# Adjacency loads of a graph attention layer: runs of 8192 bytes per partition in place of two of 4096

## The diff under test

The source view of the adjacency is now made of rows cut into `RUNS` = 4 pieces of 2048 int32 (8192 bytes), and a unit is 32 rows by four pieces: each partition receives one run of 8192 bytes, written to the same 8192 bytes of `adj_raw`. A load is still 1 MiB and 32 whole rows, and there are still 256. Since each partition now belongs to one row, `pack_blk` is 32 columns wide with four partitions to a column, and a unit's two `pack_w` blocks are its 32 rows, with exponents two apart by piece and a factor of 2 for the second half. Sizes of `pack_w`, of the matmuls and of the words do not change.

```diff
--- before.py
+++ after.py
@@ -49,8 +49,9 @@
     KC = D // P
     TILES = N // P
     WORDS = N // BITS
-    ROWS_STEP = P // BITS
     UT = BITS // UNITS
+    RUNS = BITS // UT
+    ROWS_UNIT = P // RUNS
     BANKS = WORDS // 512
     CANDS = 64
     SEG = WORDS // (CANDS // 8)
@@ -120,7 +121,7 @@
         eps_col = sb("eps_col", [P, 1])
         pack_w = sb("pack_w", [P, BITS, P], BF16)
         pack_i = sb("pack_i", [P, 1], I32)
-        pack_blk = sb("pack_blk", [P, ROWS_STEP])
+        pack_blk = sb("pack_blk", [P, ROWS_UNIT])
         ones_row = sb("ones_row", [2, P], BF16)
         place = sb("place", [2, WORDS], BF16)
         place_hi = sb("place_hi", [2, WORDS], BF16)
@@ -280,7 +281,7 @@
         ps_eT = ps_words0[:, 512:512 + H * P].rearrange("p (h m) -> p h m", h=H)
 
 
-        adj_v = adj.rearrange("(T u s n) (m e) -> T u (n m) s e", u=UNITS, s=UT, n=ROWS_STEP, m=BITS)
+        adj_v = adj.rearrange("(T u n) (m e) -> T u (n m) e", u=UNITS, n=ROWS_UNIT, m=RUNS)
         x_v = x.rearrange("(g i p) d -> g p i d", i=LOAD, p=P)
         table_v = table.rearrange("(g i p) d -> g p i d", i=LOAD, p=P)
         out_v = out.rearrange("(t p) d -> t p d", p=P)
@@ -306,7 +307,7 @@
                     n = UNITS * t + u
                     if n >= HELD:
                         sp.wait_ge(s_adj_used, n - HELD + 1)
-                    sp.dma_start(adj_raw[:, n % HELD], adj_v[t, u]).then_inc(s_adj_in[n % HELD], 16)
+                    sp.dma_start(adj_raw[:, n % HELD].rearrange("p s e -> p (s e)"), adj_v[t, u]).then_inc(s_adj_in[n % HELD], 16)
 
             load_x(0)
             for dst, src in ((uv_row[:, 0, :], weight_u.rearrange("h d o -> o (h d)")),
@@ -620,14 +621,14 @@
             const(pool.iota(place[:], [[0, WORDS // 256], [1, 256]], base=0, channel_multiplier=0, **ramp))
             const(pool.iota(place_hi[:], [[256, WORDS // 256], [0, 256]], base=0, channel_multiplier=0, **ramp))
             pool.wait_ge(s_pool_const, const.n)
-            const(pool.affine_select(pack_blk[:], pack_blk[:], [[-BITS, ROWS_STEP]], ALU.is_ge, 0.0, base=0,
+            const(pool.affine_select(pack_blk[:], pack_blk[:], [[-RUNS, ROWS_UNIT]], ALU.is_ge, 0.0, base=0,
                                      channel_multiplier=1))
 
             const(pool.affine_select(place[:], place[:], [[0, WORDS]], ALU.is_ge, 0.0, base=0, channel_multiplier=-1))
             const(pool.affine_select(place_hi[:], place_hi[:], [[0, WORDS]], ALU.is_ge, 0.0, base=-1,
                                      channel_multiplier=1))
             pool.wait_ge(s_pool_const, const.n)
-            const(pool.affine_select(pack_blk[:], pack_blk[:], [[BITS, ROWS_STEP]], ALU.is_ge, 0.0, base=BITS - 1,
+            const(pool.affine_select(pack_blk[:], pack_blk[:], [[RUNS, ROWS_UNIT]], ALU.is_ge, 0.0, base=RUNS - 1,
                                      channel_multiplier=-1))
             const(pool.tensor_tensor(place[:], place[:], place_hi[:], ALU.add))
             const(pool.memset(ident[:], 0.0))
@@ -703,15 +704,16 @@
             dve.wait_ge(s_pool_const, 14)
             dve.wait_ge(s_dve_const, 7)
             v.tensor_tensor(bit_mask[:], bit_one[:], bit_ramp[:], ALU.logical_shift_left)
-            n = step(v.tensor_single_scalar(pack_i[:], pack_i[:], BITS - 1, ALU.bitwise_and))
+            n = step(v.tensor_single_scalar(pack_i[:], pack_i[:], RUNS - 1, ALU.bitwise_and))
             after(n)
-            n = step(v.tensor_single_scalar(pack_i[:], pack_i[:], 127 + 9 + WORDS.bit_length() - 1, ALU.add))
+            n = step(v.tensor_scalar(pack_i[:], pack_i[:], UT, 127 + 9 + WORDS.bit_length() - 1, ALU.mult, ALU.add))
             after(n)
             n = step(v.tensor_single_scalar(pack_i[:], pack_i[:], 23, ALU.logical_shift_left))
             after(n)
-            for s in range(BITS):
-                last = v.tensor_scalar(pack_w[:, s, s * ROWS_STEP:(s + 1) * ROWS_STEP], pack_blk[:],
-                                       pack_i[:].bitcast(F32)[:, 0:1], None, ALU.mult)
+            for u in range(UNITS):
+                for s in range(UT):
+                    last = v.tensor_scalar(pack_w[:, u * UT + s, u * ROWS_UNIT:(u + 1) * ROWS_UNIT], pack_blk[:],
+                                           pack_i[:].bitcast(F32)[:, 0:1], float(2 ** s), ALU.mult, ALU.mult)
             const(last)
             dve.wait_ge(s_pool_const, POOL_CONSTS)
             const(v.scalar_tensor_tensor(minus_mid[:], ident[:], -0.5, before[:], ALU.mult, ALU.subtract))
```

## What the kernel has to compute

```python
h = maximum(layernorm(x), 0)                       # 8192 x 256
support = (h @ weight)                             # 4 heads of 64
f1 = support . weight_u ;  f2 = support . weight_v # per node and head
scores = leaky_relu(f1[None, :] + f2[:, None], 0.2) * adj
attn   = softmax of scores over the nonzero entries of each row
out = x + attn @ support + bias + h @ proj_w.T + proj_b
```

## The kernel as it stood

| what | value |
|---|---|
| median of three runs | 918.21 us |
| the profiled execution, its own time | 915.82 us |
| its span, first to last instruction | 914.1 us |
| mean granted TensorE clock | 0.867 |
| bytes moved by DMA | 329.84 MB, 361 GB/s over the span |

### Its profile

How to read it: one execution, slowest core, us unless ns; L and a number is a source line. 1 busy time by engine, 2 the same in 40 slices (tenths; PEclk the granted TensorE clock), 3 DMA queues, 4 the chain that set the end, 5 groups by cost and what they waited for, 6 DMA issues and landing times.

```text
span 914.1 us, 11345 instructions
## 1 busy us (share of the span) xinstructions
PE 730.2 (80%) x3015; PEld 441.9 (48%) x3015; DVE 650.9 (71%) x2785; ACT 128.6 (14%) x478; POOL 531.6 (58%) x602
## 2 busy tenths in 40 slices
PE   2979999999567878787877888787877888777854
PEld 0656666666324435454543545344443545445533
DVE  4557566666258886786879678696978779697774
ACT  0223332223110100000110000010100001110010
POOL 4434555455377765766566676666666666676350
PEclk9989999999869878788898879797887889788776
DMA  9999999999999999999999999999999999999220
GB/s 299 406 396 389 401 406 409 406 404 409 367 366 392 396 398 390 365 384 387 373 388 385 398 365 390 394 362 397 329 399 382 379 385 389 397 369 397 102 61 21
DMA packets 115393, 329.84 MB, mean 361 GB/s; under 512 B 13472, under 2 KB 40274, under 8 KB 115328
## 3 DMA queue, kind: packets, MB, share of 16 engines
q1 hardware_dynamic: 79232, 277.89, 78.6%
q0 software_dynamic: 18432, 34.30, 10.9%
q10 hardware_dynamic: 17664, 16.91, 5.3%
HBM read 328.99 MB, written 16.91 MB: 378 GB/s over the span
## 4 chain that ended last, share of the span: by engine, by line
DMA 33%; PE 31%; DVE 28%; issue 3%; POOL 3%; ACT 2%; POOLq 0%; SPq 0%; DVEq 0%; ACTq 0%
DMA adj_raw<-in_adj 23%; PE ps_agg L441 8%; PE ps_words L380 8%; DMA att<-in_x 8%; DVE att L881 6%; PE ps_two L380 5%; PE ps_two L361 3%; PE ps_agg L361 3%; DVE cand L737 3%; DVE out_tile L893 3%; PE ps_score L425 2%; DMA att<-support_table,idx 1%; DVE stats L771 1%; DMA support_table<-att 1%; DVE onehotT L825 1%
## 5 line engine op out<-in xcount | busy, mean ns | idle before, releaser
L666 POOL DMA_INDIRECT att<-support_table,idx x384 | 417.4, 1087 | 238.7 <-issue 104.1
L380 PE MATMUL ps_words<-adj_raw,pack_w 128*128 128x512 fp8e4 x640 | 190.7, 436 | 35.7 <-DMA adj_raw<-in_adj 35.7
L441 PE MATMUL ps_agg<-att,ident 128*128 128x260 f32 x640 | 182.6, 440 | 15.2 <-DVE att L881 15.2
L441 PEld LDWEIGHTS ps_agg<-att,ident 128*128 128x128 f32 x640 | 139.3, 224 | 50.6 <-issue 26.1
L380 PE MATMUL ps_two<-adj_raw,pack_w 128*128 128x512 fp8e4 x384 | 122.2, 467 | 30.1 <-DMA adj_raw<-in_adj 30.1
L380 PEld LDWEIGHTS ps_words<-adj_raw,pack_w 128*128 128x128 bf16 x640 | 63.2, 108 | 138.7 <-DMA adj_raw<-in_adj 50.8
L881 DVE TENSOR_TENSOR att<-att 128x1536 f32<-128x1536 f32 x64 | 109.5, 1750 | 0.6 <-ACT att L575 0.6
L737 DVE MAX8 cand<-ps_words 128x8 f32<-128x128 f32 x320 | 67.1, 281 | 38.5 <-PE ps_words L380 38.5
L380 PEld LDWEIGHTS ps_two<-adj_raw,pack_w 128*128 128x128 bf16 x384 | 39.5, 115 | 99.0 <-DMA adj_raw<-in_adj 44.7
L657 POOL COPY record<-att 128x8 f32<-128x8 f32 x64 | 13.7, 214 | 120.3 <-ACT att L517 120.3
L815 DVE TENSOR_SCALAR edge_slot<-edge_rec,edge_at 128x2 f32<-128x2 f32 (+1 forms) x34 | 8.3, 244 | 85.9 <-ACT edge_rec L569 85.9
(11 more groups left out here) (126 smaller groups left out, 832.5 us busy)
## 6 DMA issues: line engine op xcount, KB each, us to landing
adj_raw<-in_adj SPq DMA_DIRECT2D x256, 1024.0 KB, 15.2
support_table<-att ACTq DMA_DIRECT2D x16, 520.0 KB, 10.8
att<-in_x SPq DMA_DIRECT2D x16, 512.0 KB, 7.9
out<-out_tile ACTq DMA_DIRECT2D x64, 128.0 KB, 6.5
att<-support_table,idx POOLq DMA_INDIRECT x384
w_all<-in_proj_wT SPq DMA_DIRECT2D x2, 128.0 KB, 5.9
w_all<-in_weight SPq DMA_DIRECT2D x2, 128.0 KB, 6.3
uv_row<-in_weight_u SPq DMA_DIRECT2D x1, 128.0 KB, 3.8
```

Of the source, the lines that this page charges most:

```text
L380: mm = nc.tensor.matmul(ps_words[buffer_of(t)][:, k * 512:(k + 1) * 512], pack_w[:, u * UT + s, :], adj_low[:, n % HELD, s, k * 512:(k + 1 ...
L441: mm = nc.tensor.matmul(ps_agg[:, b, 0:ROW], ident[:] if k < OWN else onehotT[:, g % RING, b], gathered[:, g % RING, b, k], start=(k == 0) ...
L666: pool.indirect_dma_start(gathered[:, g % RING, b, k, :], None, table, bass.IndirectOffsetOnAxis(idx[:, g % RING, b, k:k + 1], 0), bounds_ ...
```

## A guess before measuring

Stage one was taken as bound by TensorE and x loads, stage two by adjacency load legs alternating with 25 us of computation. Gains of 5.8 us less 2 made 3.8 us: 914.0 us, range 904 to 926.

## On the chip

Run time went down by 1.0%.

The changed kernel takes 907.91 us (median of four runs, 907.27 to 910.52) against 917.5 us for the kernel before on the same occasions (915.63 to 918.34). The ratio is 0.9897 with a 95% interval of 0.9878 to 0.9916: 9.6 us faster. I had forecast 914.0 us in a range of 904 to 926, so the direction held, and the gain is more than twice the 4.2 us that I gave it.

What follows compares the result with a forecast made beforehand.

Steps and rivals of the forecast that it cites:

- The packets and their fixed cost: SyncE queue: 32768 fewer packets, each with a fixed cost of 7.4 ns, so loads take 2.2% less.
- the two lines: Lines through packet times of the SyncE and ScalarE queues, whole span and 100 to 230 us: intercepts 5.9 and 8.9 ns.
- nothing changes: Rival, adjacency loads: runs still cut to 4096 bytes, or overlap hides the fixed cost; 918 give or take 2, chance 0.22.
- What lies on the path, stage two: Aggregation stage: the chain's 14 adjacency load legs, 207 us in all, shorten by 2.2%, a gain of 4.6 us.
- the other 25 us of each cycle: Stage two: PE, VectorE and PE work between load legs, claimed not to depend on the loads and to hide their gain.
- the thin 4 us: Stage two, 448 to 452 us: 289 GB/s at share 0.91, taken to show the queue runs thin before a slot release.
- the whole gain counts: Rival: the queue, not the slots, decides in stage two too; 12.1 to 18.2 us come off, 900 to 906, chance 0.12.
- Stage one: Projection stage: x legs shorten 0.18 us a group, under the 0.31 us TensorE allows; six or seven groups, 1.2 us.
- The other queues: Small packets wait longer beside 8 KB ones: table stores land in 16 us; last store costs 1 us, two gathers 1 us.
- Gathers come late: Rival, stage two: `scores` waits for gathers landing after 10.17 us; 928 with gains off, 924 with them, chance 0.21.
- The sum: Whole kernel: gains of 5.8 us less costs of 2 give 3.8 us, forecast 914.0 us, chance 0.45.
- The signs: Expected: 46464 SyncE packets, share 1 to 2 points lower, 14 legs near 14.6 us; cycles over 1 us shorter means wrong.

Runs made afterwards that it cites:

- the gap: The changed kernel with 64 bytes between the halves of each partition's slot, so packets are 4096 bytes again in the changed order: 919.36 us, ratio to before 1.0002.
- the packets of 2048: The changed kernel with gaps of 64 bytes between quarters of each partition's slot, so packets are 2048 bytes: 933.77 us, ratio to before 1.0163.
- Eight slots: The kernel before with eight slots in adj_raw in place of six, packets of 4096 bytes: 915.31 us, ratio to before 0.9959.

## Looking back

### Why the prediction was right and where it was wrong

*The packets and their fixed cost*: right. The queue shows 32768 packets fewer, the gap takes the gain away, and the slopes of 4 to 8 ns stand beside the 5.9 to 8.9 ns that the two lines gave. The nearest rows of before were good enough, though the two queues differ in size and direction. What the rivals called "nothing changes" fell with the gap.

*What lies on the path, stage two*: this step failed. I multiplied 2.2% by the 207 us of the legs, 4.6 us, and said that the other 25 us of each cycle hide what the loads gain there. Against the kernels that have 4096 bytes in stage two and the changed order (39.6 and 39.7 us) pairs are 0.3 to 0.7 us shorter: the 7 ns that the packets of 2048 gave make 0.67 us for 96 packets, the fixed cost of all packets of a pair, with no part of it shown to be hidden. Against the two profiles of the kernel before they are 0.8 to 1.1 us shorter; how much of the difference is the order of the rows and how much the spread of executions is not shown. From the beginning of the gathers to group 29 the table gives 583.8 to 586.8 us for the four rows with 4096 bytes in stage two and six slots, and 572.2 to 576.9 us for the seven with 8192: 585.5 and 574.6 on average, 10.8 us less where I had 4.6. The 47 tiles that are loaded for stage two have 1504 packets fewer on each engine, 10.5 us at 7 ns. (In the first two profiles 14.0 us come off in the 13 pairs, and groups 0 to 3 take 5.9 us longer, 67.3 for 61.4, by an idle stretch that is told at the end.) A leg in the chain begins at its own issue, but most of it is time in the queue behind five other loads; a single load of 1.05 MB at 395 GB/s takes 2.7 us. So the leg was a sign of a queue that is full for most of the cycle, and the thin 4 us of the earlier trace rows were the exception: of the 125 stretches of 4 us from 300 to 800 us, 8 have a share under 0.95, 14 in the second profile. Eight slots made the legs longer and pairs no shorter than 39.7 us. The first rival, "the whole gain counts", had this mechanism, though not its place: it counted stage one as well.

*Stage one*: mis-sized, and then given away. I took 1.2 us under a limit of 0.31 us a group; the chain now sits on TensorE's floor, and the last store was issued 4.0 us sooner in the first pair of profiles and 2.4 in the second (234.5 and 232.1). Of this 2 to 3 us are the packets, 0.2 to 0.3 a group over nine groups, so the limit was right and the groups that reach it were more; the rest lies ahead of the seventh store, where kernels with the same packets also differ (116.5 to 119.0 us with 4096).

*The other queues*: the mechanism was right and the turns were counted right: 16 us was the estimate for a store's landing and 15.1 was measured. The price was not. I took 1 us for the last store, since loads stop once the slots are full; they stop only at about 244 us, so the store paid 3.9 us, all that stage one had gained. The copies waited 7.6 us in stage one, more than the few tenths I gave them, which cost nothing visible, as forecast: stores are issued 12.66 us apart there too.

*Gathers come late*: did not happen. The single wait in `scores` is 6.3 us, at the start of stage two, as before. (My price for it was counted from the span of 914.1: from the runs' 918.21 one late microsecond a cycle makes 932 with the gains off and 928 with them, outside the range that I gave.)

*The sum*: 5.8 less 2 was forecast. By the first two profiles, 4.0 less 3.9 us came from stage one, and the rest of the 8.5 us of span from stage two. By the second two, stage one and the store together lost 1.7 us (gathers from 244.8 and 246.5), and the span is 12.2 us shorter. That two of the three mis-sized terms cancelled, stage one's and the store's, was luck, and so was the fall within 904 to 926: the range reached down for the rival of the whole gain, while the forecast's own range was 909 to 917, and 907.9 is below it.

*The signs*: packets, landings and gathers came as said, and the queue's share fell by 2.3 points where I had 1 to 2. The 14 legs of 14.6 us did not come, in either profile. Of my signs of being wrong, cycles shorter by more than 1 us came in the first pair of profiles (40.2 to 39.1; 40.0 to 39.2 in the second).

### What to carry to other kernels

A load's leg in the chain of waits was not the share that a faster queue could shorten: ask what else waits in that queue, take a second profile of the same kernel, and test with more slots before a gain is scaled by the leg. The queues took turns by packets here, so a long packet in the bulk stream bought pace and slowed the small stores beside it; look for the one small transfer that a stage waits for, and give it short packets as neighbours. Counting both queues' packets in short stretches tells whether a transfer waits for its turns or behind its own queue. A gap of a few bytes in the destination separates the size of packets from the order in memory; here it cost 64 bytes of on-chip memory a run.

### What was not expected of the hardware

In twelve of the thirteen profiles the DMA engines run dry between 262 and 282 us, at the start of stage two, in kernels with packets of every size: in the thinnest 2 us their share is 0.00 to 0.59. The first profile of the kernel before is the only one without it (1.02). TensorE, VectorE and ScalarE are idle together for some us of that stretch, in that profile as well, but there the loads go on. In the changed kernel's timeline (start, us, engine, line) TensorE's edge records and row scores and what follows them on the other engines:

```profile
263.58 1.04 PE L419 MATMUL ps_list<-record,onehot 128*128 128x17 f32 x4
...
269.89 1.08 PE L426 MATMUL ps_score<-score_slot,onehotT 128*128 128x44 f32 x4 [5.27 <-issue]
...
274.10 0.20 ACT L570 ACTIVATE edge_rec<-ps_list 128x34 f32<-128x34 f32 x1 [13.88 <-issue]
...
281.13 0.25 DVE L858 TENSOR_TENSOR row_score<-ps_score,slot_pen 128x88 f32<-128x88 f32 x1 [5.28 <-remote]
```

ScalarE's copy starts 9.5 us after the matmuls that it waits for were recorded as done, and VectorE's sum 10.2 us after its own. In stretches of 1 us (columns as in the earlier trace rows) the loads run out meanwhile:

```profile
276.00:277.00 1.00, 0.00 (x0) 0.00 (x0) 0.00 (x0) 0.00 (x0) 0.79 (x1) 0.50 1.07 419
...
280.00:281.00 1.00, 0.00 (x0) 0.00 (x0) 0.00 (x0) 0.00 (x0) 0.00 (x0) 0.50 0.00 0
281.00:282.00 1.00, 0.00 (x0) 0.00 (x0) 0.79 (x3) 0.00 (x0) 0.00 (x0) 0.50 0.00 0
```

No wait of the program in the trace explains it, and its cause stays open. It does not explain the result: it is in both second profiles and in the kernel with the gap, which is as slow as before. Groups 1 and 2 start later by it (274.1 and 293.2 us for 262.8 and 284.6), and by group 5 the kernels are level again (350.6 and 350.7 us).
